# Two attentions and two feed-forwards in one kernel: the opening of its first attention laid out anew, and its query tiles made in other stages

**Profiler page.** One profiled execution on the slowest core, in us unless ns is written; L12 is line 12 of the kernel. 1 busy time (PEld: TensorE's weight loads), 2 busy tenths in 40 slices (PEclk: granted clock), 3 DMA queues, 4 the chain that ended last, 5 costly groups with the idle time before them and its releaser, 6 DMA issues.

```text
span 2296.1 us, 44489 instructions; the slowest of 8 cores (2276.9 to 2296.1 us)
## 1 busy us (share of the span) xinstructions
PE 2043.3 (89%) x14385; PEld 853.1 (37%) x14450; DVE 1125.2 (49%) x1687; ACT 1496.4 (65%) x1617; POOL 103.2 (4%) x170
## 2 busy tenths in 40 slices
PE   4676789998899989998899799889998999999899
PEld 2222224443344434443344233334443444344344
DVE  4566764346635474445202477663455345634401
ACT  3667787886576766773321488778887887788230
POOL 3100000000000000000100001000000000000000
PEclk8687889999999998999999899989999999999999
DMA  9747445542443243333666422213333333333455
GB/s 209 115 90 124 120 115 123 131 112 94 128 117 120 90 134 97 114 113 113 214 194 198 139 70 81 82 53 107 105 110 109 106 109 102 115 104 93 124 142 151
DMA packets 124489, 273.86 MB, mean 119 GB/s; under 512 B 14704, under 2 KB 27120, under 8 KB 121584
## 3 DMA queue, kind: packets, MB, share of 16 engines
q1 hardware_dynamic: 108240, 184.64, 27.5%
q0 software_dynamic: 12768, 80.10, 14.5%
q10 hardware_dynamic: 3264, 6.29, 0.8%
HBM read 266.12 MB, written 58.20 MB: 141 GB/s over the span
## 4 chain that ended last, share of the span: by engine, by line
PE 68%; DVE 10%; ACT 10%; issue 9%; DMA 2%; DVEq 0%; ACTq 0%; SPq 0%; POOL 0%; POOLq 0%
PE F L989 28%; PE F L987 15%; PE S L878 9%; PE OUTB L928 9%; ACT PR L1245 7%; PE SUMB L950 2%; DVE TMP L1377 2%; DVE PS L1430 2%; PE F L815 1%; DVE XT L1486 1%; PE F L813 1%; DMA q_d<-STG 1%; DMA XT<-xT 1%; DMA W<-wb 1%; DVE HN L1381 1%
## 5 line engine op out<-in xcount | busy, mean ns | idle before, releaser
L1245 ACT ACTIVATE PR<-S,ebias 128x1024 bf16<-128x1024 f32 x1024 | 1084.5, 1110 | 363.8 <-PE S L880 334.9
L1430 DVE TENSOR_TENSOR PS<-PR 128x1024 bf16<-128x1024 bf16 x512 | 351.1, 687 | 288.8 <-ACT PR L1245 286.9
L878 PE MATMUL S<-QR,KR 64*128 64x512 bf16 x1024 | 358.2, 397 | 69.7 <-ACT PR L1245 64.3
L989 PE MATMUL F<-HN,W 128*64 128x512 bf16 x3072 | 373.9, 396 | 24.4 <-DVE HN L1381 16.7
L880 PE MATMUL S<-QR,KR 64*128 64x512 bf16 x1024 | 360.9, 400 | 0.0
L989 PE MATMUL F<-H,W 128*64 128x512 bf16 x2838 | 340.0, 381 | 0.0
L928 PE MATMUL OUTB<-PR,VR 128*64 128x512 bf16 x2048 | 331.7, 405 | 5.0 <-DVE RSTD L1362 2.7
L989 PEld LDWEIGHTS F<-HN,W 128*64 128x64 bf16 x3072 | 188.7, 114 | 190.8 <-issue 42.3
L1486 DVE SCALAR_TENSOR_TENSOR XT<-F,bcols,XT 128x512 f32<-128x512 f32 x96 | 72.0, 750 | 315.0 <-PE F L987 233.9
L989 PEld LDWEIGHTS F<-H,W 128*64 128x64 bf16 x2838 | 163.1, 110 | 145.0 <-issue 0.8
L878 PEld LDWEIGHTS S<-QR,KR 64*128 64x128 bf16 x1024 | 75.8, 94 | 366.4 <-issue 361.9
(11 more groups left out here) (184 smaller groups left out, 1607.5 us busy)
## 6 DMA issues: line engine op xcount, KB each, us to landing
W<-wb SPq DMA_DIRECT2D x640, 256.0 KB, 2.7
wb<-wall POOLq DMA_DIRECT2D x24, 1024.0 KB, 10.3
QR<-q_d SPq DMA_DIRECT2D x64, 128.0 KB, 2.6
XT<-xT POOLq DMA_DIRECT2D x4, 2048.0 KB, 13.3
x_d<-XT POOLq DMA_DIRECT2D x4, 2048.0 KB, 8.5
XT<-x_d POOLq DMA_DIRECT2D x4, 2048.0 KB, 9.6
yT<-XT POOLq DMA_DIRECT2D x24, 256.0 KB, 2.9
q_d<-STG SPq DMA_DIRECT2D x28, 128.0 KB, 8.3
```

The source lines that it names most:

```text
L878: pe.matmul(S[:, o:o + 512], KR[0:64, ko:ko + 128], q[0:64, :], start=True, stop=True, tile_position=(0, 0))
L989: mm = pe.matmul(out[64 * h:64 * h + 64, :], lhs[:, 64 * h:64 * h + 64], rhs, start=start, stop=stop, tile_position=(0, 64 * h))
L1245: act.activation(PR[:, pb:pb + 1024], S[:, c * 1024:c * 1024 + 1024], AF.Exp, bias=ebias[:, eb:eb + 1], scale=0.125).then_inc(s_exp, 1)
L1430: dve.tensor_add(PS[:, so:so + 1024], PR[:, pb:pb + 1024], PR[:, pb + 1024:pb + 2048]).then_inc(s_ps, 1)
```

**Old kernel.**

| what | before |
|---|---|
| median of 3 runs (lowest, highest) | 2346.19 us (2292.33, 2394.52) |
| the profiled execution, its time | 2297.84 us |
| its span, slowest core (all cores) | 2296.1 us (2276.9 to 2296.1) |
| TensorE busy | 2043.3 us, 89% |
| ScalarE busy | 1496.4 us, 65% |
| VectorE busy | 1125.2 us, 49% |
| GpSimd busy | 103.2 us, 4% |
| exponentials (L1245), 1024 of 1110 ns | 1084.5 us |

**Reference program.**

```python
x = x + attn_a(layernorm(x))   # q, k, v through a width of 64, then 16 heads
x = x + ffn(layernorm(x))      # 1024 -> 4096 -> 1024, exact gelu
x = x + attn_b(layernorm(x))
x = x + ffn(layernorm(x))
...
def attn_a(z, wq, wk, wv, fcq_w, fcq_b, fck_w, fck_b, fcv_w, fcv_b, fco_w, fco_b):
    q = z @ wq @ fcq_w + fcq_b          # wq: 1024 x 64, fcq_w: 64 x 1024
    k = z @ wk @ fck_w + fck_b
    v = z @ wv @ fcv_w + fcv_b
    scores = jnp.einsum('bihd,bjhd->bhij', q, k) / 8
    attn = softmax(scores)
    out = jnp.einsum('bhij,bjhd->bihd', attn, v).reshape(b, n, 1024)
    return out @ fco_w + fco_b
```

**Patch.** The prologue's key and query blocks go through the four banks of the score tile S in place of the two of F (`P.sb`), and the first 24 squares lie in twelve places of PR. The sums of tile 2 (`stp`, 2) stand between keys, tile 2's copy in bf16 lies in KR, and tile 2 is cast earlier. In stage 1 the events of tiles 2 and 3 are spread over more batches, one key block at a time, and keys and first-tile queries are issued between a batch's second scores and its values. No batch of stage 1 issues its events between the two scores any more. The squares of the keys of tiles 2 and 3 are made by GpSimd. Only the queries of tile 1 are made in the rest of stage 1; those of tiles 2 and 3 are made in batches 3 to 33 of stage 2, and their weights are loaded again into PS.

```diff
     def phase(self, a, fine, events):
         for i in range(64):
+            events[i].sort(key=lambda e: 0 if self.rows(e) else 1 if e[:2] == ("nq", 0) else 2)
             self.steps.append((64 * a + i, self.light(a, events[i]), events[i]))
+
+    @staticmethod
+    def rows(e):
+
+        return e[0] == "ka" or e[0] == "q" and e[1] == 0
...
-        if a == 0:
-            return any(e[0] not in ("sqr", "lsq", "mv", "lex", "lap", "ebp", "wcp", "xr0", "fs")
-                       for e in events)
...
-        put(("st", 1), ("mv", 1))
+        put(("st", 1), ("mv", 1), ("cast", 2), ("fol",))
         put(*[("lsq", 2, c) for c in range(8)], ("lex", 1))
-        put(("la", 0), ("rc", 0), *[("lap", 1, cp) for cp in range(4)], ("lb", 0))
-        put(("fol",), ("cast", 2))
-        put(*keys(0, 0, 8), *squares(0, 0, 4))
-        put(("la", 1), ("na", 0, 0), *squares(0, 4, 8), ("rc", 1), ("lb", 1), ("cast", 3))
-        put(*keys(1, 0, 8), ("na", 0, 1), *squares(1, 0, 4))
-        put(*[("q", 0, 0, c) for c in range(4)], ("na", 1, 0), *squares(1, 4, 8))
-        put(*[("q", 0, 0, c) for c in range(4, 8)], ("na", 1, 1))
-        put(*[("sqr", ("q", 0, 0, c)) for c in range(4)], ("nq", 0, 0, 0))
-        put(*[("sqr", ("q", 0, 0, c)) for c in range(4, 8)], ("nq", 0, 0, 1))
-        put(("st", 2), ("ebp", 0, 0, 0), ("eb", 0, 0, 0))
+        put(("la", 0), *keys(0, 0, 4))
+        for c in range(4):
+            put(("stp", 2, 2 * c, 2 * c + 2), ("ka", 0, 4 + c), ("lap", 1, c))
+        put(("la", 1))
+        for c in range(4):
+            put(("q", 0, 0, 2 * c), ("ka", 1, 2 * c), *squares(0, 2 * c, 2 * c + 2))
+            put(("q", 0, 0, 2 * c + 1), ("ka", 1, 2 * c + 1))
+        put(("na", 0, 0), ("na", 0, 1), *squares(1, 0, 4))
+        put(*[("sqr", ("q", 0, 0, c)) for c in range(4)], ("rc", 0), ("lb", 0))
+        put(*squares(1, 4, 8), ("na", 1, 0), ("nq", 0, 0, 0))
+        put(*[("sqr", ("q", 0, 0, c)) for c in range(4, 8)], ("rc", 1), ("lb", 1), ("cast", 3))
+        put(("na", 1, 1), ("nq", 0, 0, 1), *[("lsq", 3, c) for c in range(6)])
+        put(("ebp", 0, 0, 0), ("eb", 0, 0, 0), ("mv", 2))
         ev = [[] for _ in range(64)]
-        ev[0] += [("mv", 2), ("lsq", 3, 0), ("lsq", 3, 1)]
-        ev[1] += [("lap", 2, 0), ("lap", 2, 1), ("lex", 2)]
-        ev[2] += [("lap", 2, 2), ("lap", 2, 3), ("lsq", 3, 2), ("lsq", 3, 3)]
-        ev[3] += [("la", 2), ("lsq", 3, 4), ("lsq", 3, 5)]
-        ev[4] += [("rc", 2), ("lb", 2), ("lsq", 3, 6), ("lsq", 3, 7)]
-        at = (5, 5, 6, 7, 7, 8, 9, 9)
+        for i in range(4):
+            ev[i] += [("stp", 3, 2 * i, 2 * i + 2), ("lap", 2, i)]
+        ev[0] += [("lex", 2), ("lsq", 3, 6)]
+        ev[1].append(("lsq", 3, 7))
+        ev[4].append(("mv", 3))
+        ev[5].append(("lex", 3))
+        for i in range(4):
+            ev[5 + i].append(("lap", 3, i))
+        for t, at in ((2, 5), (3, 9)):
+            ev[at].append(("part", ("la", t), 0, 4))
+            ev[at + 1].append(("la", t))
+            ev[at + 2].append(("rc", t))
+            ev[at + 3].append(("lb", t))
+        for t, at in ((2, 9), (3, 17)):
+            for c in range(8):
+                ev[at + c] += keys(t, c, c + 1) + squares(t, c, c + 1)
+            ev[at + 5].append(("na", t, 0))
+            ev[at + 9].append(("na", t, 1))
+        ev[28] += [("ebp", 0, 0, 1), ("eb", 0, 0, 1), ("fs",)]
         for c in range(8):
-            ev[at[c]] += keys(2, c, c + 1) + squares(2, c, c + 1)
-        ev[8].append(("na", 2, 0))
-        ev[10].append(("na", 2, 1))
-        ev[11].append(("stp", 3, 0, 4))
-        ev[12] += [("stp", 3, 4, 8)]
-        ev[13].append(("mv", 3))
-        ev[14] += [("lap", 3, 0), ("lap", 3, 1), ("lex", 3)]
-        ev[15] += [("lap", 3, 2), ("lap", 3, 3)]
-        ev[16].append(("la", 3))
-        ev[17] += [("rc", 3), ("lb", 3)]
-        at = (18, 18, 19, 20, 20, 21, 22, 22)
-        for c in range(8):
-            ev[at[c]] += keys(3, c, c + 1) + squares(3, c, c + 1)
-        ev[21].append(("na", 3, 0))
-        ev[23].append(("na", 3, 1))
-        ev[24] += [("ebp", 0, 0, 1), ("eb", 0, 0, 1), ("fs",)]
-        at = [25 + n * 30 // 24 for n in range(24)]
-        for n in range(24):
-            ev[at[n]].append(("q", 0, 1 + n // 8, n % 8))
-            if n % 4 == 3:
-                ev[at[n] + 1].append(("nq", 0, 1 + n // 8, n // 4 % 2))
-        ev[58].append(("ebp", 0, 1, 4))
-        ev[58].append(("eb", 0, 1, 4))
-        ev[45].append(("bt",))
+            ev[29 + 3 * c].append(("q", 0, 1, c))
+        ev[40].append(("nq", 0, 1, 0))
+        ev[52].append(("nq", 0, 1, 1))
+        ev[56] += [("ebp", 0, 1, 2), ("eb", 0, 1, 2)]
+        ev[33].append(("bt",))
         for n in range(16):
-            ev[46 + n].append(("wvo", n // 2, n % 2))
+            ev[34 + 28 * n // 16].append(("wvo", n // 2, n % 2))
         ev[54].append(("xr0", 0))
-        for n in range(13):
-            ev[3 + 4 * n].append(("wcp", 4 + n, 3 + 4 * n))
+        for n in range(10):
+            ev[3 + 6 * n].append(("wcp", 4 + n, 3 + 6 * n))
...
-            self.spread(ev, self.ups(u) + dn, t, 64)
+            ups = self.ups(u)
             if u == 0:
-                for n in range(7):
-                    ev[1 + 8 * n].append(("wcp", 17 + n, 65 + 8 * n))
+                ups += [("ebp", 0, 2, 4), ("eb", 0, 2, 4)]
+            self.spread(ev, ups + dn, t, 64)
+            if u == 0:
+                for n in range(10):
+                    ev[1 + 5 * n].append(("wcp", 14 + n, 65 + 5 * n))
+                ev[0].append(("fql",))
                 ev[3].append(("xr0", 1))
+                at = (3, 5, 7, 9, 17, 18, 20, 21, 23, 24, 26, 27, 29, 30, 32, 33)
+                for n in range(16):
+                    ev[at[n]].append(("q", 0, 2 + n // 8, n % 8))
+                    if n % 4 == 3:
+                        ev[at[n] + 1].append(("nq", 0, 2 + n // 8, n // 4 % 2))
...
+        self.sb = {}
+        for c in range(8):
+            self.sb["ka", 0, c] = c
+            self.sb["q", 0, 0, c] = 8 + 2 * c
+            self.sb["ka", 1, c] = 9 + 2 * c
+            self.nsq["ka", 0, c] = c
+            self.nsq["ka", 1, c] = 8 + c + 4 * (c // 4)
+            self.nsq["q", 0, 0, c] = 12 + c + 4 * (c // 4)
...
+            if ln == 2:
+                k = KR[:, :].rearrange("p (c n) -> p c n", c=8)
+                return k[:, c, 1536:2048] if n == 1 else k[:, c:c + n, 1536:2048]
...
-                return O[:, c * 512:c * 512 + 512]
+                return (PS if ln == 1 else O)[:, c * 512:c * 512 + 512]
...
+        def sbank(m):
+            return S[:, (m % 4) * 512:(m % 4) * 512 + 512]
+
+        def bank(ev):
+
+            return sbank(P.sb[ev]) if ev in P.sb else fbank(P.chain[ev])
+
         def nsqb(e):
+            if e < 24:
+                return PR[:, (e % 12) * 512:(e % 12) * 512 + 512]
             return NSQ[:, (e % 4) * 512:(e % 4) * 512 + 512]
+
+        def wait_squares_free(eng, e):
+
+            if e >= 24:
+                eng.wait_ge(s_fc, P.group[e // 4])
+            elif e >= 12:
+                eng.wait_ge(s_fc, P.group[e // 4 - 2])
...
+            if ev[1:3] == (0, 1):
+                return hs(8 + ev[3])
...
+        def wait_bank_of(eng, ev):
+
+            m = P.sb.get(ev)
+            if m is None:
+                wait_bank(eng, P.chain[ev])
+            elif m < 4:
+                eng.wait_ge(s_mv, 3 * (m // 2) + 3)
+            else:
+                wait_evicted(eng, banked[m - 4])
...
             else:
-                pe.wait_ge(s_mv, 6)
+                wait_evicted(pe, banked[20 + 2 * c])
+                wait_evicted(pe, banked[21 + 2 * c])
...
+            pe_events(pe, [ev for ev in events if Plan.rows(ev)])
...
+                w = W[0:64, W_FCQK:W_FCQK + 1024] if u < 2 else PS[0:64, 3072:4096]
...
-                    pe_events(pe, events, batch is not None)
+                    pe_events(pe, [ev for ev in events if batch is None or not Plan.rows(ev)],
+                              batch is not None)
...
+                elif b == 64:
+                    wait_evicted(act, ("eb", 0, 1, 2))
+                elif b == 128:
+                    wait_evicted(act, ("eb", 0, 2, 4))
+                elif b == 320:
+                    wait_evicted(act, ("eb", 1, 1, 4))
...
+            if ev[1:] == (0, 8):
+                for c in range(8):
+                    dve.wait_ge(s_q1[c], 16)
...
-                if t >= 2:
-                    gp.wait_ge(s_fc, P.done[("lb", t - 2)])
-                gp.tensor_copy(ln_raw(t, c, 2), x1(t, c, 2)).then_inc(s_pc, 1)
+                if t == 3:
+                    gp.wait_ge(s_fc, P.done[("lb", 1)])
+                gp.tensor_copy(two(ln_raw(t, c, 2)), two(x1(t, c, 2))).then_inc(s_pc, 1)
...
+        def gp_norm_squares(gp, ev):
+            wait_evicted(gp, ev)
+            e = P.nsq[ev]
+            wait_squares_free(gp, e)
+            gp.tensor_mul(nsqb(e), k_place(ev), k_place(ev)).then_inc(s_nqp, 1)
```

(134 more changed lines are left out.)

**Effect.** Slower: a run takes 1.3% more time than it did.

The changed kernel is slower. Its four executions took 2321.51 to 2323.15 us, median 2323.06 us, and the ratio to the kernel before is 1.0126 (95% interval 1.0112 to 1.0140), about 29 us more. Several executions of the kernel before, its median among them, had one die of the chip at a lower clock; the ratio leaves those out, and that is why it doesn't follow from the two medians.

The account below looks back on a forecast made before the run. Bounds: the serial prologue before the first exponential, then stage 1, where ScalarE waited 61.5 us for scores behind TensorE's side work. Sum: -10 - 40 + 8 = -42 us on 2297.8 us, about 2256 us; range 2222 to 2302 us.

Parts of the forecast that it names:

- 10 us off the prologue: Prologue: the third tile's sums leave its end (4.7 us), more banks and evictors give an estimated 6 us: minus 10 us.
- 40 us off stage 1: Stage 1: 40 of ScalarE's 61.5 us of waits for scores come back, as side work is moved, spread or sent away.
- 8 us more in stage 2: Stage 2: 16 query blocks cost 0.41 us of TensorE each, 6.6 us, with four norm groups about 8 us.
- The counter-case: Stage 1's waits are handed on, so it gives only 5 us; stage 2 loses 15 us; time about 2300 us.
- "15 us" for fuller queues in stage 2: Stage 2: the loss to its fuller queues, 15 us, in the strongest way to the other side.

**Why the prediction was wrong.**

The prediction was 2256 us, 1.8% faster; the kernel took 2323.06 us and is 1.26% slower. Three terms made the forecast: 10 us off the prologue, 40 us off stage 1, and 8 us more in stage 2. The last one failed, and the other two came out smaller.

**The step that failed: "about 8 us" for 16 query blocks in stage 2.** The prediction priced the blocks by their own work on TensorE. In the trace the stretch of stage 2 from the first projection's residual to the first down projection's grew by 73.6 us (143.3 to 216.9). The main cause is an order of issue: the stores of those blocks stand in SyncE's queue among the weight loads, each store waits there for VectorE's eviction (183.1 us in 16 waits), and the loads behind it start only then. With only the 16 stores moved to GpSimd's queue, TensorE's 50.6 us of waits for weights went to none and the stretch got 53.8 us shorter; the kernel went from 1.26% slower to 0.77% faster (2270.96 us). With 8 of the 16 moved it got 23.0 us shorter, and the kernel took 2294.9 us. With the copies of weights put back to their former places instead, the stretch didn't change (216.6 us). The diff showed this before any run: the function that issues a query's store is called in the same loop as the one that issues weights. Before the change no query store stood among weight loads, as the first load was issued at 313.88 us, when stage 1's last query store, at about 264 us, was through. The Trainium skill says it in DMA: Bandwidth & Descriptors, "Anatomy of one DMA — SWDGE (gpsimd) path": a DMA engine waits on no semaphore, and any such wait is held by the sequencer that issues the transfer, before dispatch. The trace agrees, with 183.1 us of waits on SyncE's queue while the DMA engines were busy only 0.47 of the stretch.

**The rest of that term was too small as well.** With SyncE's queue free, the blocks still cost 19.8 us in stage 2, not 8. Their busy time was priced right: TensorE was busy 137.15 us of that stretch, and 129.01 us with the blocks back in stage 1, both at a granted clock of 0.95. What the forecast left at nothing is the waiting. With the stores in GpSimd's queue TensorE waited 16.4 us in 12 waits for VectorE's evictions of up projections, which pass through the same two banks as the query blocks. That VectorE's evictions and squares of the queries (20 us more of VectorE's time in the stretch, 93.7 in place of 73.3) put those evictions late is argued from the trace, and wasn't tried alone. In stage 1 the same 16 blocks cost 5.9 us (190.3 us with them, 184.4 without), so the move had little to win.

**The clock made the pauses dearer.** The granted clock of the stretch was 0.93 before (0.95 to 0.98 on cores 0 to 3) and 0.83 after, where TensorE stood up to 9.8 us at a time; with the stores in GpSimd's queue it was 0.95. Nearly the same matmuls (1066 and 1064 in the records) were busy 154.27 us at 0.83 and 137.15 us at 0.95, so by these busy times some 17 of the 53.8 us are a slower clock and not the waits themselves.

**Stage 1, 40 us forecast: 35.0 measured.** The forecast was that ScalarE would wait less for scores, by side work in single pieces behind both groups of scores, by squares on GpSimd and by 16 query blocks fewer. These waits went from 61.5 us to 31.4 us, and TensorE's 15.2 us behind VectorE's squares went to none. Of the 35.0 us, 5.9 belong to the blocks sent away. With them back in stage 1 the kernel took 2251.53 us, 1.8% faster than before, so the other parts of the change do help. Which of them gives how much isn't shown, as the places of the keys and the squares on GpSimd weren't tried alone.

The forecast also left out a condition: the copies of weights run every sixth batch of stage 1, and before every fourth. With the copies alone put back, the kernel took 2349.2 us and stage 1 213.5 us on the slowest core, 29.3 us of it waits for query loads. On that core this is nearly the whole gain. And the forecast read 216 us for the 128 exponentials of stage 1 off a stretch that holds 134 of them, so its stage is somewhat too long.

**The prologue, 10 us forecast: 6.9 measured.** The forecast took off the 4.7 us that the third tile's sums had at the prologue's end, and left under 1 us for their new place between the keys. In the new chain they stand there from 41.31 to 50.01 us, and their pieces add up to 7.1 us. They only left the end. So the 6.9 us must come from the rest of the new order, of which no run took a part out.

**The counter-case** named waits that are handed on with stage 1 giving only 5 us, and "15 us" for fuller queues in stage 2. Stage 1 gave 35.0. The place in stage 2 was right, the size was a fifth of what came: it didn't ask which queue the stores share, and in what order.

**What to carry to other kernels.**

When a block of work moves to another stage, move its store in thought too, and read what stands behind that store in the queue that issues it: a store that waits for a compute engine turns a run of prefetches into loads made just in time. Such a store is better off in a queue behind which nobody waits; here that was GpSimd's, and it gave back 53.8 us. The price of moved work is its busy time only where neither a queue nor a pair of banks is shared with the critical work; here the price by busy time was 8 us, with shared banks 20 us, and with the shared queue 74 us.

**What the runs showed of the hardware.**

The landing time of loads of one size varied widely. Weight loads of 256 KB landed in 2.6 us at the least, 4.8 us as the median and 10.6 us at the most in the changed kernel's stretch of stage 2. With the 16 stores in GpSimd's queue the longest was 38.4 us, and TensorE waited for none of them, as the queue was ahead. With the copies closer together in stage 1, the query loads of 128 KB came to these figures (least, median, most):

```profile
DMA to landing us min/median/max: 2.1/9.0/41.4
```

In the changed kernel they were 2.0, 8.3 and 22.9 us. The Trainium skill, in DMA: Bandwidth & Descriptors, "Queues, rings and completion order", says that each DMA engine goes round the queues it has work for, packet by packet. These figures fit a small load that shares the engines with a large copy, but no run here took the copies away to show it. Unexpected too was that busy time hid the loss: the busy sums of TensorE, VectorE and ScalarE differ by less than 4 us between the two kernels, while the time differs by about 29.
